# First expert sweep run in half groups of 128 slots, plain fp32 in the first layer

## The diff under test

The first sweep of 256 slots becomes two sweeps of 128 slots (16 half groups), so that 40 static groups stand in place of 32 over the same slots. The gathers, transposes, products, gelus, bias additions and stores of half groups handle one tile of 128 columns. In the first layer half groups multiply by the unsplit weights and inputs in plain fp32, and the weights are split on VectorE during half groups 2 to 9 for the full groups behind. In the second layer half groups use the split operands. The tiles that the first half sweep needs are counted on VectorE from the counts of the first ten tiles, by an extra TensorE product and five small VectorE operations in the routing, and SyncE waits for that number first and for the whole routing's counts only before the second half sweep. The load of late weights starts at group 34 (first layer) and 30 (second) of 40 static groups, before at 24 and 20 of 32.

```diff
@@ -35,13 +35,14 @@
 GPE = TPE // GT
-STATIC = (GPE - 1) * E
+HALVES = 2 * E
+STATIC = GPE * E
 N_LATE = (3, 5)
...
 FB_SLOTS = T - CAP
-MANY = STATIC * GS // E
+MANY = (GPE - 1) * GS
 REST_ROWS = ((T * TOP_K - 1) // MANY - min(N_LATE)) * GS + FB_SLOTS
...
@@ -369,7 +377,10 @@
             sweep, e = divmod(n, E)
-            return e, e * TPE + sweep * GT
+            return e, e * TPE + (sweep if n < HALVES else (sweep - 1) * GT)
+
+        def tiles_in(n):
+            return 1 if n < HALVES else GT
@@ -421,7 +432,6 @@
                 q = moe[m]
-                sp.wait_ge(fill_ready, m + 1)
@@ -454,7 +464,7 @@
-                first_late = STATIC - 2 * N_LATE[m] - 2
+                first_late = STATIC - 2 * N_LATE[m]
                 for n in range(NG[m]):
@@ -464,7 +474,13 @@
                     if n < STATIC and n % E == 0:
-                        tiles = sp.value_load(fill[m][0:1, n // E:n // E + 1], min_val=1, max_val=NT)
+                        if n == 0:
+                            sp.wait_ge(early_ready, m + 1)
+                            tiles = sp.value_load(early[m][0:1, 0:1], min_val=1, max_val=NT)
+                        else:
+                            if n == E:
+                                sp.wait_ge(fill_ready, m + 1)
+                            tiles = sp.value_load(fill[m][0:1, n // E:n // E + 1], min_val=1, max_val=NT)
                         sp.wait_ge(landed, tiles + m * NT)
@@ -476,7 +492,8 @@
                         row = sp.value_load(late_row[m][0:1, n - STATIC:n - STATIC + 1], min_val=0, max_val=(NST - GT) * P)
-                    sp.dma_start(xg[n % XG], slots_of(slot_rows, row, GS)).then_inc(loaded[n % XG], 16)
+                    g = tiles_in(n)
+                    sp.dma_start(xg[n % XG][:, 0:g, :], slots_of(slot_rows, row, g * P)).then_inc(loaded[n % XG], 16)
                 if m:
@@ -520,13 +537,14 @@
             po.iota(iota_e[:], [[0, NT], [1, E]], base=0, channel_multiplier=0, allow_small_or_imprecise_dtypes=True).then_inc(made, 1)
-            po.iota(sweep_end[:], [[GS, GPE], [0, NT]], base=GS, channel_multiplier=0, allow_small_or_imprecise_dtypes=True).then_inc(made, 1)
+            po.iota(sweep_end[:], [[GS, GPE], [0, NT]], base=0, channel_multiplier=0, allow_small_or_imprecise_dtypes=True).then_inc(made, 1)
             po.iota(spare[:], [[P, NT]], base=NST * P, channel_multiplier=1, allow_small_or_imprecise_dtypes=True).then_inc(made, 1)
...
             po.wait_ge(made, n_made)
+            const(po.memset(sweep_end[:, 0, :], float(P)))
             const(po.iota(base_rows[0:1], [[CAP, E], [0, NT]], base=0, channel_multiplier=0, allow_small_or_imprecise_dtypes=True))
@@ -691,7 +709,8 @@
                 ac.wait_ge(moe[m].y_ready, n + 1)
-                ac.dma_start(slots_of(slot_rows, row, GS), y_sb[n % 2]).then_inc(moe[m].y_stored[n % 2], 16)
+                g = tiles_in(n)
+                ac.dma_start(slots_of(slot_rows, row, g * P), y_sb[n % 2][:, 0:g, :]).then_inc(moe[m].y_stored[n % 2], 16)
@@ -731,7 +750,8 @@
                         bias = p_sb[:, C_B1 + e * NI + c:C_B1 + e * NI + c + 1] if n < STATIC else b1_late[:, n - STATIC, c:c + 1]
-                        ac.activation(hT[s][:, c, :], ps_h[s][c], ACT.Gelu, bias=bias).then_inc(q.gelu_done, 1)
+                        cols = slice(0, tiles_in(n) * P)
+                        ac.activation(hT[s][:, c, cols], ps_h[s][c][:, cols], ACT.Gelu, bias=bias).then_inc(q.gelu_done, 1)
                     if n >= 1:
@@ -930,6 +950,11 @@
                 dv.tensor_copy(sure[:], sure_slot[:]).then_inc(sure_ready, 1)
+                step(dv.tensor_reduce(fewest_s[:], ps_sure_upto.rearrange("p e i -> p i e"), AX_X, ALU.min))
+                step(dv.tensor_scalar(short_s[:], fewest_s[:], float(P), None, ALU.is_lt))
+                step(dv.tensor_reduce(early_f[:], short_s[:], AX_X, ALU.add))
+                step(dv.tensor_scalar(early_all[:], early_f[:], float(SURE), float(NT - SURE - 1), ALU.is_ge, ALU.mult))
+                dv.scalar_tensor_tensor(early[m][:], early_f[:], 1.0, early_all[:], ALU.add, ALU.add).then_inc(early_ready, 1)
                 route_scale(m, 6)
@@ -1004,7 +1029,7 @@
                 step(dv.tensor_reduce(f, g, AX_X, ALU.max))
-                step(dv.tensor_scalar(f, f, 1.0 - E, 1.0, ALU.add, ALU.max))
+                step(dv.tensor_scalar(f, f, 1.0, 1.0, ALU.add, ALU.max))
                 if m:
@@ -1048,12 +1073,15 @@
                 def take_x(n):
-                    s = n % 2
+                    s, cols = n % 2, slice(0, tiles_in(n) * P)
                     dv.wait_ge(q.turned, n + 1)
...
                         dv.wait_ge(q.up_done, (n - 1) * NI)
-                    if n < STATIC:
-                        split(x_hi[s][:], x_lo[s][:], ps_x[s], q.x_upper, n + 1).then_inc(q.xgT_sb, 1)
+                    if m == 0 and n < HALVES:
+                        dv.tensor_copy(xT[s][:, cols], ps_x[s][:, cols]).then_inc(q.xgT_sb, 1)
+                    elif n < STATIC:
+                        split(x_hi[s][:, cols], x_lo[s][:, cols], ps_x[s][:, cols], q.x_upper, n + 1 - (0 if m else HALVES)
+                              ).then_inc(q.xgT_sb, 1)
                     else:
@@ -1069,7 +1097,9 @@
                     bias = b2[:, e * D:(e + 1) * D] if n < STATIC else b2_late[:, n - STATIC, :]
-                    dv.tensor_tensor(y_sb[s], ps_y[s], bias.unsqueeze(1).to_broadcast([P, GT, D]), ALU.add).then_inc(q.y_ready, 1)
+                    g = tiles_in(n)
+                    dv.tensor_tensor(y_sb[s][:, 0:g, :], ps_y[s][:, 0:g, :], bias.unsqueeze(1).to_broadcast([P, g, D]), ALU.add
+                                     ).then_inc(q.y_ready, 1)
@@ -1086,23 +1116,19 @@
                 finish_route(m)
-                if m == 0:
-                    split_w(0)
                 take_x(0)
-                if m == 0:
-                    split_w(1)
                 take_x(1)
                 for n in range(NG[m]):
-                    if m == 0 and n + 2 < E:
-                        split_w(n + 2)
+                    if m == 0 and 2 <= n < E + 2:
+                        split_w(n - 2)
                     if n + 2 < NG[m]:
...
                     take_y(n)
-                    if n == E - 2:
+                    if n == 2 * E - 2:
                         plan_needs(m)
-                    if n == E - 1:
+                    if n == 2 * E - 1:
                         plan_weights(m)
-                    if n == E:
+                    if n == 2 * E:
                         plan_list(m)
@@ -1276,6 +1302,7 @@
                     pe.wait_ge(sure_match, m + 1)
+                    pe.matmul(ps_sure_upto, ones[:], incl_s[:], start=True, stop=True)
                     for lhs, rhs in ((neg_tri, match_s), (ones, incl_s)):
@@ -1315,13 +1342,16 @@
                         pe.wait_ge(q.xgT_sb, n - 1)
-                    for t in range(GT):
+                    for t in range(tiles_in(n)):
                         ins = pe.transpose(ps_x[s][:, t * P:(t + 1) * P], xg[u][:, t, :], ident[:])
...
                     s, e = n % 2, n % E
+                    cols = slice(0, tiles_in(n) * P)
                     if m == 0 and n < E:
+                        pe.wait_ge(w_in[e], 32)
+                    if m == 0 and HALVES <= n < HALVES + E:
                         pe.wait_ge(w_split, (e + 1) * 2)
@@ -1333,10 +1363,14 @@
                             continue
+                        if m == 0 and n < HALVES:
+                            pe.matmul(ps_h[s][c][:, cols], w_raw[e][:, c * P:(c + 1) * P], xT[s][:, cols], start=True, stop=True
+                                      ).then_inc(q.up_done, 1)
+                            continue
                         hi, lo = (v[e][:, c * P:(c + 1) * P] for v in (w_hi, w_lo))
-                        pe.matmul(ps_h[s][c], hi, x_hi[s][:], start=True, stop=False)
-                        pe.matmul(ps_h[s][c], hi, x_lo[s][:], start=False, stop=False)
-                        pe.matmul(ps_h[s][c], lo, x_hi[s][:], start=False, stop=True).then_inc(q.up_done, 1)
+                        pe.matmul(ps_h[s][c][:, cols], hi, x_hi[s][:, cols], start=True, stop=False)
+                        pe.matmul(ps_h[s][c][:, cols], hi, x_lo[s][:, cols], start=False, stop=False)
+                        pe.matmul(ps_h[s][c][:, cols], lo, x_hi[s][:, cols], start=False, stop=True).then_inc(q.up_done, 1)
```

More of the change, by code:

```diff
@@ L63 @@
 LAG = 3
-N_MADE = 30
+N_MADE = 31
 N_PREP = 3 * 2 + 4 + 9
@@ L173, in macaron @@
         b2_late = sb("b2_late", [P, LATE_BUFS, D])
+        fewest_s = sb("fewest_s", [P, SURE])
+        short_s = sb("short_s", [P, SURE])
+        early_f = sb("early_f", [P, 1])
+        early_all = sb("early_all", [P, 1])
+        early = [sb(f"early{m}", [P, 1], I32) for m in range(2)]
         most = sb("most", [P, 1])
@@ L254, in macaron @@
         ps_sure = bank[7][:, 0:E * SURE].rearrange("p (e i) -> p e i", e=E)
```

(2 more changed lines are left out.)

## What the kernel has to compute

```python
def _L0_ffn_ref(x, Wr, W1, b1, W2, b2, fw1, fb1, fw2, fb2):
    E = 8; TOP_K = 2; CAP_FACTOR = 1.25
    def _ffn(x, w1, b1, w2, b2):
        return jax.nn.gelu(x @ w1 + b1, approximate=False) @ w2 + b2
    ...
    logits = x_flat @ Wr.T
    probs = jax.nn.softmax(logits, axis=-1)
    topk_scores, topk_experts = jax.lax.top_k(probs, TOP_K)
    topk_scores = topk_scores / jnp.clip(topk_scores.sum(-1, keepdims=True), 1e-09, None)
    cap = max(int(CAP_FACTOR * (T * TOP_K / E)), MIN_CAP)      # 1280 slots per expert
    ...
    for e in range(E):
        # tokens of expert e, in token order, take slots 0, 1, 2, ... up to cap
        ...
        y_e = _ffn(x_flat[idx], W1[e], b1[e], W2[e], b2[e])    # 128 -> 512 -> 128
        y_flat = y_flat.at[idx].add(y_e * w[:, None])
        ...
# x = x + 0.5 * ffn(layernorm(x)); x = x + attn(layernorm(x)); x = x + 0.5 * ffn(layernorm(x))
```

## Baseline

| | before |
|---|---|
| median of 3 runs (lowest to highest) | 567.11 us (566.56 to 570.89) |
| profiled execution: its own time / span of its records | 569.43 us / 567.6 us |
| TensorE matmul busy (PE) | 443.0 us, 78% of the span |
| TensorE weight load busy (PEld) | 365.5 us, 64% |
| VectorE busy (DVE) | 324.0 us, 57% |
| ScalarE busy (ACT) | 279.5 us, 49% |
| GpSimd busy (POOL) | 263.8 us, 46% |
| mean granted clock of TensorE | 0.923 of full |
| chain that ended last, by engine | PE 36%, DVE 25%, POOL 13%, DMA 12%, issue 10% |

### Profiler output for the unedited kernel

One profiled execution on the slowest core, in us unless ns is written; L12 is line 12 of the kernel. 1 busy time (PEld: TensorE's weight loads), 2 busy tenths in 40 slices (PEclk: granted clock), 3 DMA queues, 4 the chain that ended last, 5 costly groups with the idle time before them and its releaser, 6 DMA issues.

```text
span 567.6 us, 8981 instructions
## 1 busy us (share of the span) xinstructions
PE 443.0 (78%) x2811; PEld 365.5 (64%) x2818; DVE 324.0 (57%) x984; ACT 279.5 (49%) x572; POOL 263.8 (46%) x309
## 2 busy tenths in 40 slices
PE   0680699999889999999999948721989998999900
PEld 0580699999888844555445528610988998999800
DVE  4466366433243329999999988765336333252372
ACT  2661244444455398888888775710434443444300
POOL 4047777777350316543300000376777672525474
PEclk9999999999999999999999985655899999999965
DMA  9995244435642201110100000012243456544352
GB/s 263 299 353 195 88 126 126 126 90 121 193 125 81 57 20 38 28 32 24 28 2 0 0 0 2 24 53 73 94 127 107 117 156 180 168 122 108 111 138 74
DMA packets 75234, 57.71 MB, mean 102 GB/s; under 512 B 8496, under 2 KB 67760, under 8 KB 75056
## 3 DMA queue, kind: packets, MB, share of 16 engines
q1 hardware_dynamic: 47408, 30.86, 18.2%
q0 software_dynamic: 8192, 16.79, 10.5%
q10 hardware_dynamic: 19584, 9.44, 5.6%
HBM read 30.46 MB, written 26.61 MB: 101 GB/s over the span
## 4 chain that ended last, share of the span: by engine, by line
PE 36%; DVE 25%; POOL 13%; DMA 12%; issue 10%; ACT 3%; POOLq 1%; SPq 0%; DVEq 0%; ACTq 0%
PE bank L1349 15%; POOL slot_rows L566 9%; DMA total<-slot_rows 5%; DMA seed<-slot_rows 4%; PE bank L1337 4%; PE bank L1338 4%; PE bank L1339 4%; DVE x_res L1121 3%; PE bank L1319 2%; DVE stats L846 2%; POOL sig_i L582 2%; DVE scan L1188 2%; PE bank L1427 2%; PE bank L1333 2%; ACT xn_rows L662 1%
## 5 line engine op out<-in xcount | busy, mean ns | idle before, releaser
L582 POOL DMA_INDIRECT yg<-slot_rows,back x64 | 63.7, 996 | 85.1 <-DVE x_res L1121 66.1
L1072 DVE TENSOR_TENSOR y_rot<-bank,r_sb 128x256 f32<-128x256 f32 x64 | 27.1, 424 | 126.2 <-PE bank L1349 126.2
L734 ACT ACTIVATE fgt<-bank,p_sb 128x256 f32<-128x256 f32 x128 | 50.3, 475 | 98.0 <-PE bank L1339 98.0
L566 POOL DMA_INDIRECT slot_rows<-xn_rows,sure x40 | 39.0, 975 | 125.0 <-DVE sure L932 112.9
L734 ACT ACTIVATE cand<-bank,p_sb 128x256 f32<-128x256 f32 x128 | 50.3, 474 | 64.8 <-PE bank L1339 64.8
L1337 PE MATMUL bank<-x_hi,w_hi 128*128 128x256 f32 x256 | 79.4, 310 | 3.3 <-DVE x_lo L1048 3.3
L1339 PE MATMUL bank<-x_hi,w_lo 128*128 128x256 f32 x256 | 73.5, 287 | 0.0
L1338 PE MATMUL bank<-x_lo,w_hi 128*128 128x256 f32 x256 | 73.5, 287 | 0.0
L1349 PE MATMUL bank<-w_two,cand 128*128 128x128 f32 x512 | 62.3, 275 | 0.0
L1349 PE MATMUL bank<-w_two,fgt 128*128 128x128 f32 x512 | 62.3, 275 | 0.0
L1349 PEld LDWEIGHTS bank<-w_two,cand 128*128 128x128 f32 x512 | 59.9, 192 | 0.1
(11 more groups left out here) (257 smaller groups left out, 875.1 us busy)
## 6 DMA issues: line engine op xcount, KB each, us to landing
slot_rows<-y_rot ACTq DMA_DIRECT2D x72, 128.0 KB, 2.7
slot_rows<-zeros SPq DMA_DIRECT2D x2, 2560.0 KB, 15.6
total<-slot_rows SPq DMA_DIRECT2D x39, 128.0 KB, 2.2
seed<-slot_rows SPq DMA_DIRECT2D x33, 128.0 KB, 2.3
x_res<-x SPq DMA_DIRECT2D x4, 512.0 KB, 6.3
w_two<-w_ffn SPq DMA_DIRECT2D x8, 256.0 KB, 9.7
out<-x_res SPq DMA_DIRECT2D x8, 256.0 KB, 2.3
slot_rows<-zeros SPq DMA_DIRECT2D x1, 1408.0 KB, 14.9
```

The costliest lines, as they stand in the source:

```text
L566: po.indirect_dma_start(out=slot_rows, out_offset=bass.IndirectOffsetOnAxis(ap=idx[:, i:i + 1], axis=0), in_=xn_all[i // TB][:, i % TB, :] ...
L582: po.indirect_dma_start(out=dst[:, t, :], out_offset=None, in_=slot_rows[0:NST * P, :], in_offset=bass.IndirectOffsetOnAxis(ap=back[:, k, ...
L734: ac.activation(hT[s][:, c, :], ps_h[s][c], ACT.Gelu, bias=bias).then_inc(q.gelu_done, 1)
L1072: dv.tensor_tensor(y_sb[s], ps_y[s], bias.unsqueeze(1).to_broadcast([P, GT, D]), ALU.add).then_inc(q.y_ready, 1)
```

## A guess before measuring

The prediction took the kernel around the change to be bound first by a start, then by TensorE. From 567 us, +1 in the first layer and +8 in the second gave 576 us, range 563 to 592.

## Measured

New time over old: 1.0238, so slower.

The changed kernel took 582.12 us (median of 4 runs) where the kernel before took 567.67 us (4 runs): ratio 1.0238, 95% interval 1.0199 to 1.0277. One of the four runs of the changed kernel took 592.73 us, 10 us more than the next, and as a slow run stays out of the ratio. The profiled execution took 582.55 us, its records span 580.7 us, against 567.6 us before: 13.1 us longer.

What follows compares the result with a forecast made beforehand.

Steps and rivals of the forecast that it cites:

- The earlier start in the first layer: First layer's first product: could start near 56.5 us instead of 62.54, VectorE's routing coming last; 6 us gained.
- The price of plain half groups in the first layer: First layer: gather round trip of about 4.7 us per two halves, 2.35 us each; +1 us for the layer.
- the forecast's ten lost against six gained: First layer: sixteen halves take 38 us where eight groups took 28; start gains six, later savings return most of the rest.
- The earlier start in the second layer: Second layer's first products: routing ends only near 392 us, TensorE started between 394 and 398; about 3 us gained.
- The price of split half groups in the second layer: Second layer: split products near 0.11 us, 2.6 us a half, 42 us from 393.5; ninth full-size place +8 us.
- the slow clock: Second layer's start: low clock adds to the halves' 42 us; no separate size given.
- the planning pause: Second layer's half groups: a pause added to their 42 us; no separate size given.
- The fear that split products of 128 columns might cost 0.2 us: Second layer's half groups: if 128-column split products cost 0.2 us instead of near 0.11, 15 us more.

## Afterwards

### Why the prediction was right in its range and where its steps missed

The main cause of the 2.4% is the second expert layer. From its first product to the bias addition of the last of the first 256 slots of each expert, sixteen half groups took 51.15 us (396.00 to 447.15) where eight full groups took 34.41 us (397.80 to 432.21): 16.7 us more, against a start that came 1.8 us earlier and 1.8 us that came back later. Most of it is TensorE's own work: with no gather in its way it needs 2.34 us for a half group and 3.43 for a full one, and 16 x 2.34 - 8 x 3.43 = 10.0 us. About 4.1 us, by an estimate given below, are a longer stretch at the low clock. Of waits the half groups have little more: from the first product on TensorE's records show 3.1 us of waiting for gathers and 1.1 for VectorE, before 2.0 and 0.8. With half groups in the first layer only, the kernel took 1.0071 of the time before (1.0042 to 1.0101); with half groups in both layers 1.0238 (1.0199 to 1.0277).

**What fills those half groups.** Two limits lie almost on top of each other. TensorE's: the twelve split products of a half group take 1.29 us at the full clock, those of a full group 1.42 us, so halving the columns saves hardly anything on them; sixteen sets in place of eight are 16 x 1.29 - 8 x 1.42 = 9.3 us more. (Plain fp32 products do shrink: four of 128 columns took 0.90 us, four of 256 took 1.73.) The gather's: a gather waits for the output four groups earlier and mostly takes 1.8 to 1.9 us at half size against 2.2 to 2.3 us at full size. TensorE transposes and VectorE takes in the input of the group two places ahead before a group's down product and bias addition, so one round trip serves two half groups: 4.43 us with plain products, and 4.8 us with split ones, which is 2.4 for each, just above TensorE's 2.34. Letting the gathers run eight groups ahead took the ratio from 1.0238 to 1.0141, in part by gains in the first layer and by a shorter stretch at the low clock (8.8 us in its trace, in place of 12.7). Replacing the second layer's split products in half groups by one plain product with the upper part of the weights (the lower part left out) took it to 1.0118. Both together took it to 0.9944 (0.9916 to 0.9971). With both limits lifted the kernel is 0.6% faster than before, so the earlier start can pay, but the plain product with part of the weights left out is a probe and no version to keep.

On the first limit, the Trainium skill, page "TensorE: Matmul & The Clock Gate", section "LDWEIGHTS (loading the stationary operand)", puts the ns of a weight load at its column count divided by 1.2, which is 107 ns for 128 columns by estimate. The trace agrees for narrow products: split products of 128 moving columns come every 0.107 us (1.29 over 12), and those of 256 every 0.118. That the weight load is what holds the narrow ones was argued and not isolated.

On the second limit, the Trainium skill, page "DMA: Bandwidth & Descriptors", section "Anatomy of one DMA — SWDGE (gpsimd) path", gives a fixed cost near 2.0 us that does not scale with size, on GpSimd's path. The gathers here go by SyncE and agree in kind: half the bytes took 1.8 to 1.9 us in place of 2.2 to 2.3.

**The earlier start in the first layer (forecast: first product near 56.5, 6 us gained).** Right: 56.31 against 62.54, with VectorE's routing as the work that comes last before it.

**The price of plain half groups in the first layer (forecast: 2.35 us each by the gather round trip, +1 us in all).** The mechanism was right: most halves came in pairs every 4.3 to 4.6 us, the round trip of a gather. Four came only after 3.4 to 4.0 us, three of them behind gathers that took 2.6 to 3.4 us, so the mean was 2.51 us ((99.08 - 61.40) / 15). The first 256 slots ended 4.8 us later than before, where the forecast's ten lost against six gained make four. By the last group 0.5 us of that was left, since TensorE waited less in the groups behind (busy for 29.9 of 30 us between 120 and 150, before for 28.7). A term was missing: the store at the end of the layer landed after 3.69 us in place of 2.08, and the recurrent layer began 2.2 us later. In all seven traces with half groups in the first layer that store took 3.2 to 4.2 us; as the median of the 72 such stores before is 2.7, its 2.08 may have been a quick one, and the reason stays open.

**The earlier start in the second layer (forecast: 3 us).** About right: the first product came 1.8 us earlier although the stage before it ran 2.2 us late, 4.0 us in all.

**The price of split half groups in the second layer (forecast: sixteen halves of 2.6 us from 393.5, the slow clock and the planning pause named without a size, +8 us in all).** This is the step that was too small: the down product of the first full-size group behind the first 256 slots moved from 434.02 to 448.98, 15.0 us. The 2.6 us was not what fell short: its own parts, twelve products of 0.11, 0.9 for the down product and 0.1 for the transpose, add up to 2.3, and 2.3 to 2.5 us were measured between most halves at the full clock. What was mis-sized is the slow clock first, then the start and the waits.

- The slow clock: after the first product the granted clock stayed at 0.50 (1.2 GHz) for 12.7 us until it rose to 1.00 (2.4 GHz); in the kernel before it rose after 4.4 us. The 8.3 us more at half speed are worth 4.1 us by estimate, as TensorE was busy throughout. With plain products in the first four half groups of the layer the clock rose after 4.5 us.
- The start: 396.00 in place of 393.5, most of it the 2.2 us carried over from the first layer.
- The waits: the gather of one half group took 3.47 us and that of the first full-size group 3.36, and the halves held by them came after 3.7 and 4.1 us in place of 2.4. The planning pause on VectorE held one half group at 4.3 us, some 1.9 over its 2.4, where it had held one full group at 4.3 in place of 3.4.

**The sum.** 576 was forecast with a range of 563 to 592, and 582 was measured: +2.2 instead of +1 from the first layer and +10.9 instead of +8 from the second, in spans. That it came so near is in part luck: 0.2 to 0.3 us too much for each of sixteen halves, 3 to 5 us, stood against a slow clock, a start and waits that were sized too low. The fear that split products of 128 columns might cost 0.2 us did not come true at the full clock (0.107); at the low clock they took 0.21.

### What to carry to other kernels

Before a group is halved to start a stage earlier, count what does not halve: here a split product of 128 columns took nine tenths of the time of one of 256, and a gather of half the bytes took four fifths of the time. A look-ahead counted in groups shrinks with the groups; when the group is halved, the number of groups in flight has to grow, or the round trip becomes the period. When two limits lie close together, lifting either alone gives back only a part (here 0.0097 and 0.0120 of the 0.0238 lost), and only lifting both shows what the idea is worth.

### What the runs showed of the hardware

The time until the granted clock rises was not the same for all work that fills TensorE. In the second layer it rose 3.3 to 4.5 us after the first product where the stage began with plain fp32 products, 3.0 and 4.4 us after it with split products of 256 columns (4.7 and 6.1 us after the transposes right ahead of them), and only after 8.8, 12.7 and 13.0 us with split products of 128 columns, although TensorE's records show it busy without a gap in those long stretches. These are eight executions, two of them of the same kernel. In two of five traces with half groups waiting for gathers the clock also fell back to 0.50 inside the first layer's half groups, twice in each, behind waits of 1.9 to 2.0 us for a gather. In the two with the gathers ahead it did not, though one wait there lasted 2.0 and 2.1 us, so the length of the wait alone does not tell. In the second layer it fell behind a wait of 2.98 us among full groups, and behind waits of 1.4 and 2.0 us among the half groups of the two traces named first.
